# Four consecutive tokens in each partition instead of four tiles of 128 tokens

**Trace summary.** How to read it: one execution, slowest core, us unless ns; L and a number is a source line. 1 busy time by engine, 2 the same in 40 slices (tenths; PEclk the granted TensorE clock), 3 DMA queues, 4 the chain that set the end, 5 groups by cost and what they waited for, 6 DMA issues and landing times.

```text
span 792.8 us, 15671 instructions
## 1 busy us (share of the span) xinstructions
PE 584.2 (74%) x4512; PEld 428.7 (54%) x4512; DVE 684.7 (86%) x1263; ACT 454.2 (57%) x825; POOL 475.3 (60%) x504
## 2 busy tenths in 40 slices
PE   3785027668889999899999605713799999999960
PEld 1443012325566666666677405612587888888740
DVE  6887698989998989898988698797999999999907
ACT  1667269918677687849573156820356545554425
POOL 2454057866868888888888400334666777777630
PEclk9956558889999999999999955555799999999985
DMA  8522333345454545454555270200111111111119
GB/s 223 180 86 69 121 77 90 112 116 133 136 134 116 151 132 142 125 143 121 138 129 127 74 187 0 81 27 1 44 45 43 48 46 45 46 48 49 42 49 281
DMA packets 69212, 78.41 MB, mean 99 GB/s; under 512 B 10896, under 2 KB 44150, under 8 KB 69136
## 3 DMA queue, kind: packets, MB, share of 16 engines
q1 hardware_dynamic: 54320, 57.32, 25.8%
q0 software_dynamic: 9216, 17.85, 8.1%
q10 hardware_dynamic: 5600, 2.24, 1.0%
HBM read 62.43 MB, written 15.99 MB: 99 GB/s over the span
## 4 chain that ended last, share of the span: by engine, by line
PE 34%; DVE 8%; issue 3%; DMA 2%; ACT 2%; POOL 2%; SPq 0%; ACTq 0%; POOLq 0%; DVEq 0%
PE po L917 7%; PE pb L917 4%; PE ph L901 4%; PE ph L895 3%; PE ph L903 3%; PE ph L902 2%; PE pb L872 2%; PE pb L1005 2%; POOL arena L299 2%; PE po L808 2%; DMA big<-results 1%; DVE x L1190 1%; PE px L883 1%; DVE x L1195 1%; PE po L914 1%
## 5 line engine op out<-in xcount | busy, mean ns | idle before, releaser
L512 POOL DMA_INDIRECT results<-res,pair_of x144 | 146.3, 1016 | 72.1 <-issue 35.9
L506 POOL DMA_INDIRECT xrow<-rows,row_of x144 | 142.2, 988 | 44.9 <-issue 26.7
L664 ACT ACTIVATE arena<-ph 128x512 f32<-128x512 f32 x144 | 86.3, 600 | 105.3 <-PE ph L903 104.6
L917 PE MATMUL po<-w2f,arena 128*128 x864 | 123.1, 285 | 0.0
L1295 DVE TENSOR_TENSOR_SCAN work<-decay,pb 128x512 f32<-128x512 f32 x86 | 104.3, 1213 | 16.1 <-PE pb L872 15.9
L872 PE MATMUL pb<-work,idf 128*128 128x512 f32 x214 | 115.3, 629 | 1.0 <-DVE x L1330 0.6
L901 PE MATMUL ph<-xrT,w1h 128*128 128x128 f16 x576 | 112.1, 222 | 0.1
L903 PE MATMUL ph<-xrT,w1l 128*128 128x128 f16 x576 | 111.4, 220 | 0.0
L902 PE MATMUL ph<-xrT,w1h 128*128 128x128 f16 x576 | 111.1, 220 | 0.0
L917 PEld LDWEIGHTS po<-w2f,arena 128*128 128x128 f32 x864 | 104.7, 191 | 2.3 <-issue 0.4
L1287 DVE TENSOR_TENSOR pb<-work,pb 128x512 f32<-128x512 f32 x128 | 87.2, 687 | 1.6 <-PE pb L848 1.1
(11 more groups left out here) (222 smaller groups left out, 1317.8 us busy)
## 6 DMA issues: line engine op xcount, KB each, us to landing
work<-c_rows SPq DMA_DIRECT2D x64, 256.0 KB
c_ring<-c_rows SPq DMA_DIRECT2D x64, 256.0 KB, 3.4
decay<-in_w SPq DMA_DIRECT2D x16, 256.0 KB, 3.3
w2f<-in_w SPq DMA_DIRECT2D x8, 512.0 KB, 7.0
rows<-rows SPq DMA_DIRECT2D x16, 256.0 KB, 2.2
decay<-results SPq DMA_DIRECT2D x16, 256.0 KB, 4.0
big<-results SPq DMA_DIRECT2D x16, 256.0 KB, 4.7
xrow<-rows,row_of POOLq DMA_INDIRECT x144, 3.1
```

The costliest lines, as they stand in the source:

```text
L506: e.indirect_dma_start(xrow[:, b % XR, :], None, rows_dram[l], bass.IndirectOffsetOnAxis(row_of[:, b:b + 1], 0)).then_inc(s_row[b % XR], 16)
L512: e.indirect_dma_start(res_dram[l], bass.IndirectOffsetOnAxis(pair_of[:, b:b + 1], 0), res[:, b % RR, :], None, bounds_check=NRES - 1, oob ...
L664: e.activation(hid_f[:, b % FR, :], ph[:, b % 2, :], ACT.Gelu).then_inc(s_gelu, 1)
L917: ins = e.matmul(o, hid_f[:, b % FR, c * P:(c + 1) * P], w2f[:, bass.ds(en * HID + (l * NE * HID + c * D), D)], start=False, stop=(c == HC ...
```

**Timings so far.**

| what | before |
|---|---|
| time, median of 3 runs (lowest to highest) | 793.47 us (792.72 to 794.28) |
| the profiled execution's own time | 794.59 us |
| its span | 792.8 us |
| DVE / PE / POOL / ACT busy | 684.7 / 584.2 / 475.3 / 454.2 us |
| 12 to 70 us (first stage): DVE / PE busy | 51.94 / 43.26 of 58.00 us |
| 95 to 450 us (scan and blocks): DVE / PE busy | 322.24 / 299.06 of 355.00 us |
| 457 to 482 us (results of layer 0 added): DVE busy, DMA share | 23.50 of 25.00 us, 0.52 |
| 556 to 769 us (heads and blocks): DVE / PE busy | 190.42 / 200.24 of 213.00 us |
| 769 to 792.8 us (results of layer 1 added, output): DVE busy, DMA share | 14.65 of 23.80 us, 0.93 |
| packets under 512 B / under 2 KB / all | 10896 / 44150 / 69212 |

**Computes.**

```python
x = L0_attn_x                                   # (16, 256, 128) float32
xn = _layernorm(x, axis=-1)
x = x + _L0_attn_ref(xn, ...) + _L0_ffn_ref(xn, ...)
xn = _layernorm(x, axis=-1)
x = x + _L1_attn_ref(xn, ...) + _L1_ffn_ref(xn, ...)

def _L0_attn_ref(x, ...):
    ...
    A_bar = jnp.exp(delta[..., None] * A)
    Bx = (delta * x)[..., None] * B_sel[:, :, None, :]
    _, all_h = lax.associative_scan(_assoc_op, (A_bar, Bx), axis=1)   # along the sequence
    y = jnp.sum(C_sel[:, :, None, :] * all_h, axis=-1)
    return y + D_param * x

def _L0_ffn_ref(x, gate_w, w1, b1, w2, b2):
    ...
    top_w, top_i = jax.lax.top_k(probs, TOP_K)
    h = jax.nn.gelu(jnp.einsum('td,ndh->tnh', xt, w1) + b1, approximate=False)
    out_all = jnp.einsum('tnh,nhd->tnd', h, w2) + b2
    ...
```

**Change tried.** In a group, partition p now holds the tokens 4 p to 4 p + 3, so that a partition's part of x, of the stored rows, of the results and of the output is one contiguous stretch in DRAM: 2 KB where it was four pieces of 512 bytes. The scan still needs the tokens in their order, so the copy to xT permutes the columns, the gate of layer 0 reads xT with a stride of four elements, and the addition of the skip term permutes back. In both layers the two lists of indices are converted from the ranks' order (tile, partition) to rows of DRAM by five more integer operations.

```diff
--- before.py
+++ after.py
@@ -259,6 +259,14 @@
         FIRST = 10
         PART = TILES // XIN
 
+        def in_order(v):
+
+            return v.rearrange("c (p t) -> c t p", t=TG)
+
+        def by_tile(v):
+
+            return v.rearrange("c (t p) -> c t p", t=TG)
+
         def group(g):
             return bass.ds(g * GC, GC)
 
@@ -361,8 +369,8 @@
         def _(e):
             part = TILES // XIN
             for i in range(XIN):
-                e.dma_start(x[:, i * part:(i + 1) * part, :],
-                            a["x"][i * part * P:(i + 1) * part * P, :].rearrange("(t p) d -> p t d", p=P))\
+                e.dma_start(x_all[:, i * part * D:(i + 1) * part * D].rearrange("p (g c) -> p g c", c=GC),
+                            a["x"][i * part * P:(i + 1) * part * P, :].rearrange("(g p t) d -> p g (t d)", p=P, t=TG))\
                     .then_inc(s_x[i], 16)
             small = [(gate[:, 1, :], a["gate_1"]), (bgate[:, :], a["bg"].to_broadcast([P, NE]))]
             small += [(b1[:, (2 * k + l) * NE * HC:(2 * k + l + 1) * NE * HC], a[f"b1_{l}"])
@@ -395,8 +403,8 @@
             for l in range(2):
                 for g in range(GROUPS):
                     e.wait_ge(s_rlo, l * GROUPS + g + 1)
-                    e.dma_start(rows_dram[l][g * GC:(g + 1) * GC, :].rearrange("(t p) c -> p t c", p=P),
-                                rows[:, g % 2, :, :]).then_inc(s_rout[g % 2], 16)
+                    e.dma_start(rows_dram[l][g * GC:(g + 1) * GC, :].rearrange("(p t) c -> p (t c)", p=P),
+                                rows[:, g % 2, :, :].rearrange("p t c -> p (t c)")).then_inc(s_rout[g % 2], 16)
                     if l == 0:
                         e.wait_ge(s_cT, g + 1)
                         e.dma_start(c_dram[:, group(g)], c_stage[112:128, g % 2, :]).then_inc(s_cst[g % 2], 16)
@@ -429,9 +437,9 @@
 
                         e.wait_ge(s_x1, g + (1 + l * GROUPS))
                         for k in range(2):
-                            e.dma_start(results(l, 2 * q + k).rearrange("p (t c) -> p t c", t=TG),
+                            e.dma_start(results(l, 2 * q + k),
                                         res_dram[l][bass.ds(g * GC + k * NTOK, GC), :].rearrange(
-                                            "(t p) c -> p t c", p=P)).then_inc(s_back[q], 16)
+                                            "(p t) c -> p (t c)", p=P)).then_inc(s_back[q], 16)
 
 
         @block.gpsimd
@@ -580,7 +588,7 @@
 
             def channels_out(g):
                 e.wait_ge(s_xnT, g + 1)
-                e.copy(xT[:, group(g)], py).then_inc(s_xT, 1)
+                e.copy(in_order(xT[:, group(g)]), by_tile(py)).then_inc(s_xT, 1)
 
             def c_out(g):
 
@@ -784,8 +792,8 @@
                     weight(1, g)
                 if g >= 2:
                     e.wait_ge(s_x1, g - 2 + (GROUPS + BACK + 1))
-                    e.dma_start(out[bass.ds((g - 2) * GC, GC), :].rearrange("(t p) d -> p t d", p=P),
-                                x[:, bass.ds((g - 2) * TG, TG), :]).then_inc(s_out, 16)
+                    e.dma_start(out[bass.ds((g - 2) * GC, GC), :].rearrange("(p t) d -> p (t d)", p=P),
+                                x_all[:, group(g - 2)]).then_inc(s_out, 16)
             e.wait_ge(s_out, 16 * GROUPS)
 
 
@@ -805,7 +813,8 @@
 
                 for t in range(TG):
                     at = (g * TG + t) * NE
-                    ins = e.matmul(po[:, at:at + NE], src[:, tile(g, t)], gate1[:, :] if l else gate[:, 0, :],
+                    tokens = src[:, tile(g, t)] if l else in_order(src[:, group(g)])[:, t, :]
+                    ins = e.matmul(po[:, at:at + NE], tokens, gate1[:, :] if l else gate[:, 0, :],
                                    start=True, stop=True)
                 ins.then_inc(s_lg, 1)
 
@@ -1101,6 +1110,12 @@
                 st.seq(e.tensor_scalar(empty, v, 0.0, float(NRES + P), ALU.is_equal, ALU.mult))
                 st.seq(e.scalar_tensor_tensor(out=pair_of[:, :], in0=v, scalar=float(-P), in1=empty,
                                               op0=ALU.add, op1=ALU.add))
+                at_tile, at_row = row_of[:, :], empty.bitcast(I32)
+                e.tensor_scalar(at_tile, pair_of[:, :], P.bit_length() - 1, TG - 1, ALU.logical_shift_right, ALU.bitwise_and)
+                e.tensor_scalar(at_row, pair_of[:, :], P - 1, TG.bit_length() - 1, ALU.bitwise_and, ALU.logical_shift_left)
+                st.seq(e.tensor_scalar(pair_of[:, :], pair_of[:, :], 2 * NRES - GC, None, ALU.bitwise_and))
+                st.seq(e.tensor_tensor(at_row, at_row, at_tile, ALU.bitwise_or))
+                st.seq(e.tensor_tensor(pair_of[:, :], pair_of[:, :], at_row, ALU.bitwise_or))
                 e.tensor_scalar(row_of[:, :], pair_of[:, :], NTOK - 1, None, ALU.bitwise_and).then_inc(s_idx, 1)
 
             def route(l):
@@ -1321,7 +1336,7 @@
             def skip_in(g):
 
                 e.wait_ge(s_ysum, upto(summed, g * NS + NS - 1))
-                e.scalar_tensor_tensor(out=yT, in0=xT[:, group(g)], scalar=cols[:, 1:2], in1=py,
+                e.scalar_tensor_tensor(out=by_tile(yT), in0=in_order(xT[:, group(g)]), scalar=cols[:, 1:2], in1=in_order(py),
                                        op0=ALU.mult, op1=ALU.add).then_inc(s_yT, 1)
 
             def end_scan(g):
```

**Forecast.** Vector and scalar engines were taken to stand still for 512-byte pieces only at the start, between the layers and at the end: 793.5 - 4.7 + 2.5 = 791.3 us, 790.8 with slightly quicker output writes, range 787.5 to 796.

**After the run.** The kernel now needs 0.56% more time.

| what | before | after |
|---|---|---|
| time, median (lowest to highest) | 793.24 us (792.43 to 794.28, 8 runs) | 797.91 us (796.19 to 798.94, 8 runs) |
| ratio to before, 95% interval | | 1.0056 (1.0045 to 1.0067) |
| the profiled execution's own time, its span | 794.59, 792.8 us | 799.22, 797.5 us |
| begin of the scan (its first multiplication) | 108.18 us | 110.57 us |
| first multiplication to the last skip addition | 342.36 us | 344.64 us |

The kernel became 4.7 us slower by the medians, 4.4 us by the ratio.

The account below looks back on a forecast made before the run.

Parts of the forecast that it names:

- The step that failed: First stage and scan: permuted copies and skip addition keep their element counts, so only 0.5 us was allowed for them.
- the gain of the larger pieces: Start, turn between layers and end: larger transfers save 4.7 us, plus slightly quicker output writes, 791.3 to 790.8 us.
- the index operations: Before the row indices in each layer: five small integer operations, about 0.23 us each, delay the gathers 1 us a layer.
- The rival named in the prediction: Gate: strided weight loads double from 0.315 us, perhaps 1 us a group shows, kernel 799 us; slower in general had 0.18.
- at the end: Last stage: first pair about 1 us sooner, DVE hardly interrupted afterwards, 3 us saved, DVE's pace the new limit.
- between the layers: Turn between layers: DVE waits 4.0 us for the first results, then runs without a gap; 1 us taken off.
- at the start: Start of the kernel: DVE waits 5.6 us for x; 0.7 us taken off.
- the output writes: End of the kernel: slightly quicker output writes move the forecast from 791.3 to 790.8 us.
- the wait for results: Last stage: of 20.7 us from first issue to last output issue, about 6 are waiting, since DVE needs 14.6.
- the transfers queue: Last stage: sixteen issues take 13.83 us, 0.86 each, read as transfers queueing, so fewer pieces would help.

**Why the prediction was wrong.**

The prediction was 790.8 us, with a range of 787.5 to 796 and a chance of 0.60 for faster; the kernel took 797.9 us where before takes 793.2.

**The main cause.** The copies that put the tokens in order, and the skip addition that puts them back, step through SBUF in strides of four float32 elements, 16 bytes, and such an operation takes much longer: the copy on ACT 1.07 us instead of 0.59, the skip addition on DVE 1.13 us instead of 0.74, for the same 512 elements per partition. With every access contiguous again, and the rest of the change kept, the kernel took 793.8 us: 3.9 us of the change's cost are these accesses. The five integer operations that convert the row indices cost about 2.5 us more by the times (with 1.2 us of uncertainty), and the larger pieces bring only 2.0 us; together that is the 4.4 us by which the change is slower by the ratio.

**The step that failed** is "the permuted copies and the skip addition keep their element counts; I allow 0.5 us for them". The count of elements is not what sets the duration when the stride changes. The 0.5 us had no row behind it and should have been a range up to the 7.0 us that the two costs add up to (eight times 0.49 and 0.39 us). The profile of before held a warning: one ACT copy there reads SBUF at a stride of eight float32 elements, 32 bytes, and takes 0.65 us for 256 elements per partition (0.1 us of it overlaps the instruction before), where contiguous copies of ACT out of PSUM took 0.26 us for 128 elements and 0.59 us for 512:

```profile
L726 ACT COPY wkv<-wqkv 128x256 f32<-128x256 f32 x1 | 0.7, 652 | 0.0
```

A kernel with mixed forms shows which operand costs: with PSUM alone strided the skip addition took 0.74 us, with xT in SBUF alone strided 1.13 to 1.14 us; a copy that read PSUM at a stride of 128 elements and wrote SBUF contiguously took 0.59 us. The Trainium skill states the rule on its page Advanced Engine Details and Errata, section SBUF Cachelines: SBUF has lines of 16 bytes, and a pattern that touches a different line at each access pays for it. The measured 0.39 and 0.49 us agree with it.

**A second step failed by nearly as much.** Of the 7.1 us between the forecast and the measured time, 3.4 us lie in this allowance (0.5 us put, 3.9 measured), 3.2 us in the gain of the larger pieces (5.2 us put, 2.0 measured) and 0.5 us in the index operations (2 us put, 2.5 measured). With the strides priced right and the rest as it stood, the forecast would still have been 3.7 us too low.

**How it reached the end.** The copies lie between transposes and products in each group of the first stage, so with them strided the scan began at 110.57 us, and with all eight copies writing contiguously at 107.19 us; that kernel took 796.2 us. During the scan DVE is nearly always busy (310.4 of the 342.4 us before), and the eight longer skip additions, 3.1 us, lengthened it by 2.4 us by the traces. All eight traces agree on that: up to the last skip addition the scan takes 342.1 to 342.6 us in the four kernels where this addition reads contiguously, 344.2 to 345.3 us in the three where it does not, and 343.75 us in the one where half of them do. The times show less. Undone one at a time, the copies gave back 1.1 us and the skip addition 0.8 us by the ratios, each with an uncertainty of about 1.5 us. So the 3.9 us are shown for the strided accesses together; how they divide is shown by the traces alone, and those vary too: two kernels with the same first stage began the scan at 107.28 and 108.05 us, and with every second copy strided it began at 110.35 us, nearly as late as with all.

**The rival named in the prediction** (the gate's strided weight loads double, and the kernel takes 799 us) gave a time that is close for a reason that is not so. Where TensorE was granted a clock of 1.0 (2.4 GHz), a strided load did take 329 ns instead of 192; at 0.5 (1.2 GHz) it took 330 instead of 334, and the average of layer 0 rose from 297 to 331 ns, by 11%. With the gate alone contiguous the kernel took 798.4 us, no less than the changed kernel, and with the gate alone strided in the first stage the scan began no later (107.19 us) than with nothing strided (107.28 us).

**The gain from larger pieces** was put at 3 us at the end, 1 us between the layers, 0.7 us at the start and 0.5 us in the output writes. With everything but the pieces undone the kernel took 791.5 us, a gain of 2.0 us (1.0 to 2.9). At the end the mis-sized term is the wait for results: from the first issue to the last output issue DVE was not adding for about 6 us, of which half was taken as saved. With the pieces alone this stretch was 19.6 us instead of 20.7, so 1.1 us were saved. The wait for the first pair fell only from 3.7 to 3.4 us, the pauses between DVE's first and last addition from 2.3 to 1.5 us, and the tail after its last addition, with the output writes, from 2.7 to 2.5 us. The windows of before, of the changed kernel and of the one with the pieces alone, over the last stage (length; busy time of PE, PEld, DVE, ACT, POOL; clock, DMA share, GB/s):

```profile
769.40:792.80 23.40, 0.00 (x0) 0.00 (x0) 14.65 (x40) 10.22 (x32) 0.00 (x0) 0.50 0.95 269
```

```profile
774.20:797.50 23.30, 0.00 (x0) 0.00 (x0) 14.65 (x40) 10.21 (x32) 0.00 (x0) 0.53 0.78 270
```

```profile
768.32:790.40 22.08, 0.00 (x0) 0.00 (x0) 14.64 (x40) 10.21 (x32) 0.00 (x0) 0.53 0.84 285
```

The bytes are the same, so the rate only repeats the length. The DMA engines' busy share fell from 0.95 to 0.78 and 0.84, and the stage became 0.1 and 1.3 us shorter. That the transfers queue, read from sixteen issues in 13.83 us, did not mean that cheaper ones let DVE run on: the results have four pairs of buffers, and the ninth issue (773.90 us with the pieces alone) waits until the first group has been added (773.87 us), so that the stage is set in turn by landing times, DVE and this wait. I did not test that last reading by adding buffers.

Between the layers DVE's wait fell from 4.0 to 3.5 us, the right mechanism at half the size. At the start DVE's wait for x was 0.9 us shorter in the changed kernel and 0.2 us with the pieces alone, but TensorE still waited for the last of the small loads, until 12.0 and 12.5 us where it was 11.8; with the pieces alone the scan began only 0.1 us earlier than before.

**The index operations** were put at 1 us a layer. The gathers did wait about that much longer for their indices in each layer, 10.0 us in both together where it was 8.1. In layer 1 the traces show 1.0 us between mask and indices. In layer 0 the scan does not show it: it took 342.1 us with and without them. The times of the two kernels differ by 2.5 us, with 1.2 us of uncertainty; a part of that is not accounted for.

**What to carry to other kernels.**

Before a permutation is put into an engine's access pattern, ask which memory carries the stride, and look in the profile for an operation that already has one. Here the same permutation was free on the PSUM side (a copy that reads PSUM strided and writes SBUF contiguously, 0.59 us) and cost 83% on the SBUF side. Transfers that queue don't say that larger pieces bring time: look at how long the first one takes to land, and at what the later ones wait for.

**What the runs showed of the hardware.**

Strides of 16 bytes in SBUF cost ACT 0.49 us per 512 float32 written in each partition and DVE 0.39 us per 512 read; the strides in PSUM, 16 bytes read by DVE and 512 bytes read by ACT, cost nothing that can be seen. TensorE's weight loads at a stride of 16 bytes in SBUF took 329 to 330 ns whether the granted clock was 1.0 or 0.5, where contiguous ones took 192 ns at 1.0 and 334 ns at 0.5; no time could be won back from them here. With four times the piece size, at the same 270 GB/s in the last stage, the DMA engines were busy 0.78 instead of 0.95 of the time.
